# Position MLP in a deformable-attention kernel: the maximum taken row by row with the fold between, subtractions moved by one double row, weight loads moved behind the bias loads

### Which function is being tuned?

```python
pos = grid_q[:, :, None, :] - grid_kv[:, None, :, :]          # 16 heads x 1024 queries x 64 samples
bias = jnp.sign(pos) * jnp.log1p(jnp.abs(pos))
bias = jax.nn.relu(bias @ cpb_w1 + cpb_b1)                    # layer one, 128 channels
bias = jax.nn.relu(bias @ cpb_w2 + cpb_b2)                    # layer two, 128 x 128
bias = (bias @ cpb_w3 + cpb_b3).reshape(b, GROUPS, H * W, Hd * Wd)
sim = jnp.einsum('bhid,bhjd->bhij', qh, kh) + bias
attn = jax.nn.softmax(sim, axis=-1)
...
h1 = jax.nn.gelu(jnp.einsum('bchw,oc->bohw', xn2, mlp_w1) + ...)
```

### Which lines change?

The maximum of a double row becomes two instructions, one a row, each of which raises `h1`; TensorE waits for `h1` at each row. From the fourth double row on, the fold stands between the two maxima instead of ahead of them. The subtractions of the tables stand behind double rows 3, 5, 7 and 13 of a head instead of 4, 6, 8 and 14. In the attention stage the eight weight loads are issued in a loop of their own, after all bias loads and the load of the output weights.

```diff
                 last.then_inc(y_mm, 1)
-                if r == 0:
-                    pe.wait_ge(h1, i + 1)
+                pe.wait_ge(h1, row + 1)
...
                 if i >= 3:
-                    fold(i - 3)
                     dve.wait_ge(l2, 2 * CH * (i - 2))
...
-                nc.vector.tensor_tensor(hw[i % 3].rearrange("p r (m j) -> p r m j", j=J),
-                                        words_x.unsqueeze(1).to_broadcast([P, 2, W, J]),
-                                        words_y[:, 2 * n:2 * n + 2].unsqueeze(2).to_broadcast([P, 2, W, J]), ALU.max).then_inc(h1, 1)
-                if bg and n == 4:
+                for r in range(2):
+                    if i >= 3 and r:
+                        fold(i - 3)
+                    nc.vector.tensor_tensor(hw[i % 3][:, r].rearrange("p (m j) -> p m j", j=J), words_x,
+                                            words_y[:, 2 * n + r].unsqueeze(1).to_broadcast([P, W, J]), ALU.max).then_inc(h1, 1)
+                if bg and n == 3:
                     low(bg, 3)
-                if bg + 1 < BG and n in (6, 8, 14):
-                    low(bg + 1, (6, 8, 14).index(n))
+                if bg + 1 < BG and n in (5, 7, 13):
+                    low(bg + 1, (5, 7, 13).index(n))
...
                 if a == 0 and bg >= 2:
-                    act.wait_ge(h1, PER_BG * (bg - 1))
+                    act.wait_ge(h1, H * (bg - 1))
                 if a and bg:
-                    act.wait_ge(h1, PER_BG * bg - (PER_BG // 2 if half == 0 else 0))
+                    act.wait_ge(h1, H * bg - (H // 2 if half == 0 else 0))
...
                 if g == 1:
                     sp.dma_start(OW, K.dram["out_wT"]).then_inc(ow_in, 16)
+            for g in range(BLK):
                 part = slice(g * FC // BLK, (g + 1) * FC // BLK)
                 sp.dma_start(K.WR[:, part], K.dram["mlp_w"][:, part]).then_inc(K.mlp_in, 16)
```

### What does the profiler show before the change?

One profiled execution on the slowest core, in us unless ns is written; L12 is line 12 of the kernel. 1 busy time (PEld: TensorE's weight loads), 2 busy tenths in 40 slices (PEclk: granted clock), 3 DMA queues, 4 the chain that ended last, 5 costly groups with the idle time before them and its releaser, 6 DMA issues. The chain is left out here.

```text
span 2909.3 us, 45362 instructions
## 1 busy us (share of the span) xinstructions
PE 2720.3 (94%) x19977; PEld 1356.7 (47%) x19977; DVE 2170.1 (75%) x1159; ACT 1665.2 (57%) x2588; POOL 100.4 (3%) x65
## 2 busy tenths in 40 slices
PE   7399999999999999999999999999699999999893
PEld 3334334333343333433433334344478888757551
DVE  5499999999999999999999999998442221224347
ACT  2467776777777777777677777776432222211335
POOL 0000000000000000000000000000422000000004
PEclk9699999999999999999999999999899999999997
DMA  1100000000001000000000000000600000200001
GB/s 68 44 19 22 23 29 8 29 29 15 29 10 33 22 16 28 21 23 29 9 28 29 16 29 8 29 12 1 191 1 0 1 1 0 83 0 1 0 1 58
DMA packets 37606, 72.22 MB, mean 25 GB/s; under 512 B 20961, under 2 KB 21921, under 8 KB 35745
## 3 DMA queue, kind: packets, MB, share of 16 engines
q1 hardware_dynamic: 37344, 69.19, 7.3%
q0 software_dynamic: 64, 0.13, 0.0%
HBM read 60.45 MB, written 8.86 MB: 24 GB/s over the span
## 5 line engine op out<-in xcount | busy, mean ns | idle before, releaser
L735 PE MATMUL l_ps<-mlp_w,W2H 128*64 128x512 f16 x8192 | 1365.7, 392 | 19.0 <-DVE mlp_w L767 19.0
L767 DVE TENSOR_TENSOR mlp_w<-words_x,words_y 128x4096 f32<-128x4096 f32 x256 | 1131.4, 4420 | 0.0
L735 PE MATMUL l_ps<-mlp_w,W2L 128*64 128x512 f16 x4096 | 802.0, 388 | 0.0
L735 PEld LDWEIGHTS l_ps<-mlp_w,W2H 128*64 128x64 f16 x8192 | 455.1, 108 | 550.8 <-issue 117.3
L815 ACT ACTIVATE relu_bottom<-l_ps 128x512 f32<-128x512 f32 x1024 | 612.7, 598 | 74.8 <-PE l_ps L735 0.7
L815 ACT ACTIVATE mlp_w<-l_ps 128x512 f32<-128x512 f32 x684 | 408.6, 597 | 275.7 <-PE l_ps L735 247.5
L753 DVE SCALAR_TENSOR_TENSOR mlp_w<-relu_bottom,sign_ratio,mlp_w 128x2048 f32<-128x2048 f32 x171 | 401.6, 2349 | 81.0 <-ACT relu_bottom L815 80.9
L735 PEld LDWEIGHTS l_ps<-mlp_w,W2L 128*64 128x64 f16 x4096 | 229.0, 108 | 179.6 <-issue 0.5
L815 ACT ACTIVATE relu_top<-l_ps 128x512 f32<-128x512 f32 x340 | 203.0, 597 | 132.6 <-PE l_ps L735 118.6
L723 PE MATMUL l_ps<-y_rows,y_weights_halves 12*128 12x512 bf16 x2048 | 202.4, 385 | 41.5 <-ACT relu_bottom L815 29.3
L753 DVE SCALAR_TENSOR_TENSOR relu_top<-relu_bottom,sign_ratio,relu_top 128x2048 f32<-128x2048 f32 x85 | 199.8, 2350 | 42.2 <-ACT relu_bottom L815 42.2
(11 more groups left out here) (343 smaller groups left out, 2600.6 us busy)
## 6 DMA issues: line engine op xcount, KB each, us to landing
table_pos<-pos_table SPq DMA_DIRECT2D x64, 512.0 KB, 3.7
mlp_w<-in_mlp_w SPq DMA_DIRECT2D x8, 1024.0 KB, 8.7
X<-in_x SPq DMA_DIRECT2D x8, 512.0 KB, 8.1
bias_scratch<-bias_rows SPq DMA_DIRECT2D x64, 64.0 KB, 2.0
mlp_w_hi<-bias_scratch SPq DMA_DIRECT2D x16, 256.0 KB, 6.7
out<-Q SPq DMA_DIRECT2D x8, 512.0 KB, 2.7
y_rows<-y_pieces SPq DMA_DIRECT2D x192, 12.0 KB
xn_b<-in_out_wT SPq DMA_DIRECT2D x1, 1024.0 KB, 8.4
```

Of the source, the lines that this page charges most:

```text
L735: last = nc.tensor.matmul(out[q][a * DH:(a + 1) * DH, :], w[:, half], h[a][:, :, k], start=False, stop=stop, tile_position=(0, a * DH))
L767: nc.vector.tensor_tensor(hw[i % 3].rearrange("p r (m j) -> p r m j", j=J), words_x.unsqueeze(1).to_broadcast([P, 2, W, J]), words_y[:, 2 ...
```

### How fast was the old version?

| what | value |
|---|---|
| median of 3 runs | 2907.51 us (2906.9 to 2910.02) |
| the profiled execution: own time, span | 2911.1 us, 2909.3 us |
| mean granted TensorE clock | 0.975 of full speed |
| TensorE matmul (PE) busy | 2720.3 us, 94% |
| VectorE (DVE) busy | 2170.1 us, 75% |
| ScalarE (ACT) busy | 1665.2 us, 57% |
| 250 to 1000 us, inside the position MLP | PE 737.9, DVE 704.5, ACT 543.5 of 750 us |
| 2010 to 2100 us, end of the position MLP and attention | PE 70.6, DVE 52.2, ACT 42.7 of 90 us; DMA 54% |

### What was expected?

TensorE was taken to set the position MLP's pace, busy 737.9 of 750 us; gains of 29 + 2 + 6 = 37 us gave 2870.5 us, with 2862 to 2885 us holding it 8 times in 10.

### What happened to the run time?

Run time went down by 1.4%.

The changed kernel takes 2869.18 us (median of 4 runs, 2864.96 to 2870.74) against 2908.77 us before (4 runs): a ratio of 0.9861, 95% interval 0.9844 to 0.9878, or 39.6 us. The profiled execution took 2870.26 us with a span of 2868.5 us, at a mean granted TensorE clock of 0.974 (0.975 before).

The account below looks back on a forecast made before the run.

Parts of the forecast that it names:

- TensorE's bank waits: Position MLP: subtractions one double row earlier end ScalarE's 1.76 us waits and TensorE's 28 of 1.0 us; about 29 us.
- The start: First layer-two matmul: waits for a single row's maximum, 2.2 us, not a double row's 4.4; stage starts 2 us earlier.
- The attention stage: VectorE waits 21.5 us for bias loads behind weight loads; 12.0 remain, 6 of the other 9.5 us are gained.
- eight weight loads of 3.6 to 3.9 us each: Attention stage, counterterm: started together only after the last bias load, they may end about when the projection needs them.
- The danger named, a costlier maximum: Position MLP: if the split costs 0.6 us a double row, VectorE becomes the limit, losing some 38 us: 2938 us.

### Why was the prediction right?

The forecast was 2870.5 us, as a sum of 29, 2 and 6 us; 2869.18 us was measured. The main cause of the gain is the earlier subtraction: made alone in the kernel before, it took the time from 2908.56 to 2878.85 us, 29.7 of the 39.6 us, and ended all 28 of TensorE's waits.

- **TensorE's bank waits, 29 us forecast.** The argument was that TensorE sets the pace of the position MLP and loses only 1.0 us at a time, 28 times in the stage's middle, to a ScalarE that had waited 1.76 us for VectorE's subtraction; the subtraction one double row earlier ends that wait, and 1.76 is more than 1.0. It was right in mechanism and size: with that part alone the waits of both engines are gone, and the stretch from the first layer-two matmul to the last store of biases took 30.2 us less (1896.72 to 1866.50 us).
- **What the forecast did not see.** The split maximum, with the fold (VectorE's joining of the two halves that the ReLU leaves) between its two rows, attacks the same stall. With the subtractions left in their old place and all else changed, ScalarE's wait was 1.20 us and TensorE's 0.46 us; that kernel took 2886.39 us, with that stretch 13.9 us under the kernel before. So the two parts overlap: the 30 us are had by the subtractions alone, or about 14 of them by the split with the fold between alone, but not both sums. The forecast's sum came out because it credited the row-wise maximum with the start only. Whether the split or the fold's new place gives the 14 us was not tested.
- **The start, 2 us forecast.** From the first maximum to the first layer-two matmul it took 4.47 us before and 2.33 us after, 2.1 us less, and the same two figures, 2.33 and 4.47, stand in every kernel with the split and every one without.
- **The attention stage, 6 us forecast.** The profile shows 9.2 us less, of which about 1.6 us are a stretch at a lower TensorE clock in the profiled run before: with the same attention code and the subtractions alone moved the stage took 67.5 instead of 69.0 us. The moved loads alone took 7.4 us off the time (interval 4 to 11), so the term was small by about 1.5 us, which the times alone can't tell from nothing. The forecast counted 6 of the 9.5 us of waits for bias loads behind the first, because the load of the output weights would stay in the way and TensorE and GpSimd would bound the later rounds. Both were seen, but smaller: 0.5 us of wait was left for the bias load behind the output weights, and VectorE's waits for TensorE and GpSimd together grew by 1.5 us. It also feared eight weight loads of 3.6 to 3.9 us each at the end. Those durations are the time that SyncE spent on issuing, not that of the loads: issued in a row, all eight took 5.72 us, the DMA engines were nearly idle (2% and less) from 2072 to 2084 us, and ScalarE's first cast of the weights began at 2076.12 us, 1.8 us into the projection as before. No wait for the weights shows there.
- **The danger named, a costlier maximum.** The forecast put the split at 0.1 us more per double row; at 0.6 us more VectorE would have become the limit and lost some 38 us (26 by its rounded figures, 7.5 less 7.4 us over 256 double rows; 38 by the unrounded 7.56 and 7.41). Two one-row maxima in a row take 4.49 us where one of a double row took 4.42, so 0.07 us. VectorE was busy 723 of 750 us and still waited for TensorE.
- **The rest.** The part ahead of the first maximum and the part behind the attention stage, with unchanged code, moved by -0.8 and +1.2 us between the two profiled runs. Over the five kernels' profiled runs the last part lay between 789.6 and 794.2 us, so a difference of 1 or 2 us in the total can't be read from one run.

### What carries over to other kernels?

When the pacing engine shows a small wait that repeats (1.0 us, 28 times), follow it back through the engine it names: the reader of its banks was itself waiting on a third engine, and moving a short instruction there by one step gave 1% of the kernel. The Trainium skill ("Perfetto Trace Analysis", section "Identifying Performance Opportunities") says that such regular gaps on the engine that should be saturated can mean too few buffers; here the number of banks stayed at seven and the gaps went, so it is worth asking first why a bank is freed late. Put small loads that the next step needs ahead of large ones that are needed later, on the same queue: here that alone gave 7.4 us. And before a stretch's difference is put down to the change, look at the same stretch in a kernel that leaves its code as it was: here that took 1.6 us off a reading of 9.2.

### What did the runs show of the hardware?

- The stall is a wait beyond a slack: ScalarE's extra 1.76 us cost TensorE 1.01 us, 1.20 us cost 0.46 us, and none cost none. By the two points, an estimate, some 0.75 us of the wait costs TensorE nothing and what goes beyond costs its full length; that the seven banks take it up is likely, but their number was not changed in any run.
- A split VectorE instruction costs less than its durations say. The page's means, 2287 ns for a row and 4420 ns for a double row, would make the split 154 ns dearer, but two in a row span 4.49 us, 70 ns more, because one starts before the other's end is recorded: after the change a maximum of 2.28 us began at 871.95 and the subtraction behind it at 874.15, not 874.23.
- The time that SyncE spends on issuing a load is no measure of the load: the issues of the 1 MB weight loads had a median of 3.6 us between the bias loads and 0.53 us when issued one behind the other at the end (432 to 1512 ns), where each then took a median of 14.0 us to land instead of 8.7. What holds an issue up is open: before, one weight load issued right behind the 1 MB of output weights, whose issue took 3.47 us, took 0.43 us.
